# GpSimd's sums of both tiles in one add of 512, and new orders on all engines, in the memory stage of a macaron block

### What does this kernel compute?

```python
# x: (2, 4096, 256) f32; D = 256, 64 quaternions per token
x = x + 0.5 * ffn(layernorm(x))
x = x + memory(layernorm(x))
x = x + 0.5 * ffn(layernorm(x))

def memory(x):
    keys = (x @ Wk.T + bk).reshape(B, L, 64, 4)
    keys = keys / maximum(norm(keys), 1e-12)
    values = (x @ Wv.T + bv).reshape(B, L, 64, 4)
    bound = quat_mul(values, keys)               # 16 products, 12 sums
    memory = cumsum(bound, axis=1)
    retrieved = quat_mul(memory, quat_conj(keys)).reshape(B, L, D)
    retrieved = retrieved / sqrt(positions)
    normed = layernorm(retrieved) * ln_g + ln_b
    return x + (normed @ Wo.T + bo)
```

### What does the change do?

Both tiles' products lie interleaved in one buffer, component by component, so that each of POOL's adds takes both tiles (512 per partition): six adds in a step in place of twelve. Their semaphores are one for both tiles. Readers of a single tile (PE, ACT) take it out with a stride. DVE makes both bind products back to back and stores x one step earlier; PE, POOL and ACT have new orders; the last step's moments are taken by DVE (`bn_stats`).

```diff
-        bhalf = sb("bhalf", [P, 2, 2, D])
-        rhalf = sb("rhalf", [P, 2, 2, D])
-        bound = kact[:, :, :].rearrange("p b (t n) -> p b t n", n=D)
-        ret = sb("ret", [P, 2, 2, D])
+        bprod = xn[:, :, :, :].rearrange("p i t n -> p (i t n)").rearrange("p (c n) -> p c n", n=2 * Q)
+        rprod = gating_buffers[:, :, :].rearrange("p i n -> p (i n)").rearrange("p (c n) -> p c n", n=2 * Q)
+        bhalf = sb("bhalf", [P, 2, 2 * D])
+        rhalf = sb("rhalf", [P, 2, 2 * D])
+        bound = kact[:, :, :]
+        ret = sb("ret", [P, 2, 2 * D])
+
+        def of_tile(rows, b, i):
+            return rows[:, b, :].rearrange("p (c t n) -> p t c n", t=2, n=Q)[:, i, :, :]
...
+        def bind_half(j, b, h):
             s = 2 * j + b
             if h == 0:
+                for i in range(2):
+                    nc.gpsimd.wait_ge(bprod_done[i], s + 1)
+                need(nc.gpsimd, bound_done, s)
+                nc.gpsimd.tensor_tensor(quarters(bhalf[:, 0, :]), picked(bprod, BIND_PLUS), picked(bprod, BIND_MINUS), ALU.subtract)
             else:
+                nc.gpsimd.tensor_tensor(quarters(bhalf[:, 1, :]), picked(bprod, BIND_REST[0]), picked(bprod, BIND_REST[1]),
+                                        ALU.add).then_inc(bhalf_done, 1)
+        def bind_total(j, b):
+            s = 2 * j + b
+            nc.gpsimd.wait_ge(bhalf_done, s + 1)
+            need(nc.gpsimd, after_done[1], s - 1)
+            nc.gpsimd.tensor_tensor(bound[:, b, :], bhalf[:, 0, :], bhalf[:, 1, :], ALU.add).then_inc(bound_done, 1)
...
 # DVE, one step
             bind(*at(j, b, 1), 0)
+            bind(*at(j, b, 1), 1)
         retrieve(j, b, 0)
-        if has(b, 1):
-            bind(*at(j, b, 1), 1)
         if has(b, 2):
             key_sum(j + 1, b)
-        if has(b, -3):
-            store_x(*at(j, b, -3))
+        if has(b, -2):
+            store_x(*at(j, b, -2))
+        retrieve(j, b, 1)
         if behind:
             ln_inverse(*at(j, b, -1))
-        retrieve(j, b, 1)
         if has(b, 2):
             key_inverse(j + 1, b)
...
 # ACT, one step
         if ahead:
             add_normalized(j + 1, b)
+            key_square(j + 1, b)
         if has(b, -1):
             ret_means(*at(j, b, -1))
-        if ahead:
-            key_square(j + 1, b)
...
 # POOL, one step
+                        if has(b, 1):
+                            bind_sums(*at(j, b, 1))      # two halves and the total, 512 each
+                        ret_sums(j, b)                   # likewise
...
 # PE, one step
+                        if has(b, -1):
+                            sum_after(*at(j, b, -1), 1)
+                        sum_upto(j, b, 0)
                         if has(b, 2):
                             transposes(j + 1, b)
                         if has(b, -2):
                             ret_transposes(j - 1, b)
-                        sum_upto(j, b, 0)
-                        if has(b, -1):
-                            sum_after(*at(j, b, -1), 1)
                         if has(b, 2):
                             project_keys(j + 1, b)
                         if last_but_one:
                             warm()
+                        if has(b, 2):
+                            project_values(j + 1, b)
+                        if has(b, -2):
+                            output(j - 1, b)
                         sum_after(j, b, 0)
                         sum_upto(j, b, 1)
                         if last_but_one:
                             next_transposes()
-                        if has(b, 2):
-                            project_values(j + 1, b)
-                        if has(b, -2) and has(b, 2):
-                            output(j - 1, b)
```

More of the change, by code:

```diff
@@ L173, in macaron @@
         n_spread = sb("n_spread", [P, 2, 2, D])
+        last_st = sb("last_st", [P, 2, STAT])
+        last_mv = sb("last_mv", [P, 2, 2])
         n_std = sb("n_std", [P, 2, 2])
@@ L183, in macaron, with components @@
         khat = sb("khat", [P, 2, 2, D])
-        bprod = xn[:, :, :, :].rearrange("p i t (c n) -> p i (t c) n", n=Q)
-        rprod = gating_buffers[:, :, :].rearrange("p i (c n) -> p i c n", n=Q)
-        bhalf = sb("bhalf", [P, 2, 2, D])
-        rhalf = sb("rhalf", [P, 2, 2, D])
-        bound = kact[:, :, :].rearrange("p b (t n) -> p b t n", n=D)
-        ret = sb("ret", [P, 2, 2, D])
+        bprod = xn[:, :, :, :].rearrange("p i t n -> p (i t n)").rearrange("p (c n) -> p c n", n=2 * Q)
[6 more added lines that the diff above has]
+            return rows[:, b, :].rearrange("p (c t n) -> p t c n", t=2, n=Q)[:, i, :, :]
+        def components(ap):
+            return ap.rearrange("p (c n) -> p c n", n=Q)
         normed = sb("normed", [P, 2, D])
@@ L245, in macaron @@
         ffn_sems = [{n: sem(f"f{i}_{n}") for n in FFN_SEMS} for i in range(2)]
-        MEM_SEMS = ["x_st_done", "x_mv_done", "x_moments_done", "x_var_done", "x_power_done", "x_std_done", "x_rstd_done", "x_shift_done", "x_scales_done", "x_gain_done", "mean_done", "squares_done", "std_done", "rstd_done", "xn_done", "T_done", "xnT_done",
+        MEM_SEMS = ["x_st_done", "x_mv_done", "x_moments_done", "x_var_done", "x_power_done", "x_std_done", "x_rstd_done", "x_shift_done", "x_scales_done", "x_gain_done", "mean_done", "squares_done", "last_st_done", "last_mv_done", "std_done", "rstd_done", "xn_done", "T_done", "xnT_done",
                     "res_done", "K_done", "V_done", "ksq_done", "ksum_done", "above_done", "knorm_done",
@@ L252, in for_tiles @@
             return [sem(f"m_{name}{i}_done") for i in range(2)]
-        bprod_done, bhalf_done, bound_done = for_tiles("bprod"), for_tiles("bhalf"), for_tiles("bound")
-        rprod_done, rhalf_done, ret_done = for_tiles("rprod"), for_tiles("rhalf"), for_tiles("ret")
+        bprod_done, rprod_done = for_tiles("bprod"), for_tiles("rprod")
+        bhalf_done, bound_done, rhalf_done, ret_done = (sem(f"m_{name}_done") for name in ("bhalf", "bound", "rhalf", "ret"))
         upto_done, after_done = for_tiles("upto"), for_tiles("after")
@@ L269, in quarters @@
             return ap.rearrange("p (y x n) -> p y x n", y=2, x=2)
-        def bind_half(engine, j, b, i, h):
+        def bind_half(j, b, h):
             s = 2 * j + b
-            p = bprod[:, i, :, :]
             if h == 0:
-                engine.wait_ge(bprod_done[i], s + 1)
-                need(engine, bound_done[i], s)
-                engine.tensor_tensor(quarters(bhalf[:, i, 0, :]), picked(p, BIND_PLUS), picked(p, BIND_MINUS), ALU.subtract)
-            else:
-                engine.tensor_tensor(quarters(bhalf[:, i, 1, :]), picked(p, BIND_REST[0]), picked(p, BIND_REST[1]),
-                                     ALU.add).then_inc(bhalf_done[i], 1)
@@ L291, in ret_half @@
+        def ret_half(j, b, h):
             s = 2 * j + b
-            p = rprod[:, i, :, :]
             if h == 0:
-                engine.wait_ge(rprod_done[i], s + 1)
-                need(engine, ret_done[i], s)
-                engine.tensor_tensor(quarters(rhalf[:, i, 0, :]), picked(p, RET_PLUS), picked(p, RET_MINUS), ALU.subtract)
-            else:
-                engine.tensor_tensor(quarters(rhalf[:, i, 1, :]), picked(p, RET_REST[0]), picked(p, RET_REST[1]),
-                                     ALU.add).then_inc(rhalf_done[i], 1)
@@ L301, in ret_total @@
-        def ret_total(engine, j, b, i):
+                for i in range(2):
+                    nc.gpsimd.wait_ge(rprod_done[i], s + 1)
+                need(nc.gpsimd, ret_done, s)
+                nc.gpsimd.tensor_tensor(quarters(rhalf[:, 0, :]), picked(rprod, RET_PLUS), picked(rprod, RET_MINUS), ALU.subtract)
+            else:
+                nc.gpsimd.tensor_tensor(quarters(rhalf[:, 1, :]), picked(rprod, RET_REST[0]), picked(rprod, RET_REST[1]),
+                                        ALU.add).then_inc(rhalf_done, 1)
@@ L302, in ret_total @@
+        def ret_total(j, b):
             s = 2 * j + b
-            engine.wait_ge(rhalf_done[i], s + 1)
-            need(engine, m["normed_done"], s - 1)
-            engine.tensor_tensor(ret[:, b, i, :], rhalf[:, i, 0, :], rhalf[:, i, 1, :], ALU.add).then_inc(ret_done[i], 1)
+            nc.gpsimd.wait_ge(rhalf_done, s + 1)
+            need(nc.gpsimd, m["normed_done"], s - 1)
+            nc.gpsimd.tensor_tensor(ret[:, b, :], rhalf[:, 0, :], rhalf[:, 1, :], ALU.add).then_inc(ret_done, 1)
         def key_low(engine, ops, e, j, b):
@@ L655, in all_products @@
                     nc.vector.tensor_tensor(
-                        dst[:, i, :, :].rearrange("p (a b) n -> p a b n", a=4),
+                        dst[:, :, i * Q:(i + 1) * Q].rearrange("p (a b) n -> p a b n", a=4),
                         of.rearrange("p (a n) -> p a n", n=Q).unsqueeze(2).to_broadcast([P, 4, 4, Q]),
@@ L664, in bind @@
                     dve.wait_ge(m["V_done"], s + 1)
-                    need(dve, bhalf_done[i], s)
+                    need(dve, bhalf_done, s)
```

(66 more changed lines are left out.)

1 line of the change is left out of this document (removed).

### What did one profiled run look like?

One profiled execution on the slowest core, in us unless ns is written; L12 is line 12 of the kernel. 1 busy time (PEld: TensorE's weight loads), 2 busy tenths in 40 slices (PEclk: granted clock), 3 DMA queues, 4 the chain that ended last, 5 costly groups with the idle time before them and its releaser, 6 DMA issues.

```text
span 629.1 us, 11811 instructions
## 1 busy us (share of the span) xinstructions
PE 604.0 (96%) x3280; PEld 516.2 (82%) x3281; DVE 541.5 (86%) x1008; ACT 475.2 (76%) x1053; POOL 530.0 (84%) x616
## 2 busy tenths in 40 slices
PE   6999999999997899999999999999879999999997
PEld 4878998989876688888888888887658989899896
DVE  6999999998878999999999999999969878788673
ACT  5767676777565798988898988988777777767662
POOL 1779888897847899999999999999927998988863
PEclk9999999999998899999999999999999999999999
DMA  7740000000000000000000000000001122110221
GB/s 240 235 161 2 1 2 0 0 0 2 2 0 1 1 2 0 1 2 0 0 0 0 0 0 0 0 0 2 1 2 34 34 68 68 34 67 33 68 68 67
DMA packets 19283, 18.79 MB, mean 30 GB/s; under 512 B 1328, under 2 KB 19248, under 8 KB 19248
## 3 DMA queue, kind: packets, MB, share of 16 engines
q1 hardware_dynamic: 19248, 18.36, 8.9%
HBM read 9.97 MB, written 8.39 MB: 29 GB/s over the span
## 4 chain that ended last, share of the span: by engine, by line
POOL 28%; PE 26%; issue 13%; ACT 1%; DVE 1%; POOLq 0%
PE bank L1307 13%; PE bank L1355 8%; POOL kact L287 7%; POOL bhalf L280 7%; POOL rhalf L298 6%; POOL ret L305 6%; PE bank L1328 2%; POOL bhalf L278 1%; PE bank L1485 1%; POOL rhalf L296 1%; PE bank L1374 1%; POOL xk_lo L312 0%; ACT xn L825 0%; PE bank L1475 0%; POOLq L35 0%
## 5 line engine op out<-in xcount | busy, mean ns | idle before, releaser
L1440 PE MATMUL bank<-wkv_centred,m_xnT 128*128 128x256 f32 x512 | 123.5, 385 | 3.7 <-DVE khat L649 3.7
L1355 PE MATMUL bank<-wffn,kact 128*128 128x256 f32 x512 | 116.5, 380 | 0.7 <-DVE wkv_centred L403 0.6
L1440 PEld LDWEIGHTS bank<-wkv_centred,m_xnT 128*128 128x128 f32 x512 | 98.6, 194 | 18.8 <-issue 4.7
L1355 PEld LDWEIGHTS bank<-wffn,kact 128*128 128x128 f32 x512 | 95.0, 190 | 13.4 <-DVE wkv_centred L403 1.0
L312 POOL TENSOR_TENSOR xk_lo<-xk,xk_hi 128x1024 fp32r<-128x1024 f32 x30 | 71.1, 2369 | 39.6 <-ACT xk_hi L841 39.6
L1162 POOL TENSOR_TENSOR res<-res,gating_buffers 128x1024 f32 (+1 forms) x31 | 74.7, 2410 | 13.3 <-DVE gating_buffers L453 13.0
L655 DVE TENSOR_TENSOR xn<-bank,khat 128x1024 f32<-128x1024 f32 x64 | 77.9, 1219 | 1.3
L655 DVE TENSOR_TENSOR gating_buffers<-bank,khat 128x1024 f32<-128x1024 f32 x64 | 77.8, 1217 | 0.0
L1155 POOL TENSOR_TENSOR xr_lo<-xr,xr_hi 128x1024 fp32r<-128x1024 f32 x30 | 71.2, 2374 | 1.3
L1485 PE MATMUL bank<-wo_centred,normedT 128*128 128x256 f32 x256 | 65.6, 385 | 2.4 <-ACT normedT L998 1.3
L1307 PE MATMUL bank<-wffn_hi,xr_hi 128*128 128x256 f32 x240 | 67.5, 281 | 0.0
(11 more groups left out here) (143 smaller groups left out, 1580.3 us busy)
## 6 DMA issues: line engine op xcount, KB each, us to landing
res<-x SPq DMA_DIRECT2D x15, 512.0 KB, 4.3
out<-res SPq DMA_DIRECT2D x15, 512.0 KB, 2.9
res<-x SPq DMA_DIRECT2D x2, 256.0 KB, 2.9
out<-res SPq DMA_DIRECT2D x2, 256.0 KB, 2.1
wffn<-w_k SPq DMA_DIRECT2D x1, 256.0 KB, 4.7
wffn<-w_r SPq DMA_DIRECT2D x1, 256.0 KB, 5.7
wo<-w_o SPq DMA_DIRECT2D x1, 256.0 KB, 5.9
wffn<-w_v SPq DMA_DIRECT2D x1, 256.0 KB, 6.2
```

Source lines behind the costliest of these rows:

```text
L1355: last = nc.tensor.matmul(dst[:, i, :], x[:, f, i * P:(i + 1) * P], wffn[:, w, f, :], start=f == 0, stop=f == FC - 1)
L1440: last = nc.tensor.matmul(dst[:, i, :], m_xnT[:, f, i * P:(i + 1) * P], wkv_centred[:, f, col:col + D], start=i == 0 and f == 0, stop=f == ...
```

### How fast was the old version?

| | |
|---|---|
| median of 3 runs | 634.93 us (631.97 to 635.07) |
| profiled execution: time, span | 631.17 us, 629.1 us |
| PE, PEld busy | 96%, 82% |
| DVE, ACT, POOL busy | 86%, 76%, 84% |
| chain that ended last: POOL, PE, issue | 28%, 26%, 13% |
| mean granted clock of PE | 0.993 |

### What happened to the run time?

Run time went up by 8.3%.

The changed kernel takes 686.01 us (684.99 to 688.64) against 634.38 us before: a ratio of 1.083 (95% interval 1.080 to 1.086), 51.6 us slower. Both medians are of four runs; the first run of the changed kernel, 684.99 us, is the profiled one, and the profiled one of before took 631.17 us.

The account below looks back on a forecast made before the run. TensorE's chain with VectorE was to bound the step: 7.7 us work, 1.7 us wait and some 0.2 us for key projections, 9.6 us in place of 8.24 over some 29 steps, 40 us more: 675 us, range 655 to 690.

Parts of the forecast that it names:

- what it expected of less work for GpSimd: Memory stage: six adds of 512 make GpSimd no slower, probably under 8 us a step in place of 8.24.
- "after" alone: Memory stage, TensorE's queue: "after" of tile 1 directly follows the second "upto" and waits for VectorE's product of that sum.
- 7.7 us of TensorE's work: Memory stage: TensorE's real work per step, about 7.7 us, towards which a step could fall with wide adds.
- 1.7 us of the wait: TensorE's standstill per step: 0.39 us until the matmul ends, 1.22 us product, about 0.04 us each way.
- 0.2 us for the key projections behind their transposes: TensorE, per step: some 0.2 us more, as key projections follow their own transposes with less between.
- 8.24 us: Memory stage before the change: length of a step, taken as 140/17 us, nearly twelve GpSimd adds of 733 ns.
- 29 had been counted: Memory stage: some 29 full steps, each taking 9.6 us in place of 8.24.
- the forecast was 40: Memory stage: 40 us more in all, from 9.6 in place of 8.24 us over some 29 full steps.
- mere spacing: TensorE, memory stage: of the 1.43 us per step without a load, about half is only spacing.
- The microsecond that VectorE's moments of the last tile might give back: End of the stage: the last tile's moments on VectorE may give back a microsecond.
- The first half of the reading: Memory stage before the change: GpSimd sets the pace with twelve adds of 256 in a step of 8.24 us.
- The second half: Memory stage: six adds of 512, taken alone, would let the step fall towards TensorE's 7.7 us.

### Why was the prediction right?

It was right in the direction, in the time, 675 us forecast and 686.01 measured, and in the mechanism: the new order makes TensorE stand still in every step until VectorE has made a product. Some of its terms were too small, it left out one cost, and what it expected of less work for GpSimd didn't come.

**The main cause.** In the changed kernel TensorE's queue has nothing to do between the second "upto" of a step (the sum of the tokens up to each) and the work that needs VectorE's answer to it. In the trace it ends the loads of "upto", and "after" (the sum of the tokens behind), the next in the queue, loads 1.79 us later, when VectorE has made the product of that sum (1.22 us). Before, value projections, output product and transposes stood between the two. With the output product alone (1.95 us on TensorE) moved back behind "upto", and the store of x placed to suit it, the kernel took 644.4 us: 41.6 of the 51.6 us were gone, and a step fell from 10.16 to 8.51 us. The order of TensorE alone, put into the kernel before, made that one 722.4 us; it stores x late, which adds a second wait, of TensorE for that store.

The Trainium skill, Perfetto Trace Analysis, section "Tensor Engine Instruction (MATMUL, LD_WEIGHTS)", says that VectorE, ScalarE and GpSimd are strictly first in, first out, that TensorE reorders to a limited degree, in that it can pull weight loads ahead of matmuls in flight, and that the end of a matmul in the trace is estimated. The trace agrees as far as it goes: from 340.61 to 342.40 us no load and no matmul passed the waiting "after". Its start at 342.40 us follows the recorded end of VectorE's product, 342.34, so that this end of the wait doesn't rest on an estimate.

**The wait was read as one tie, and it was three.** The prediction named "after" alone as what waits for VectorE. Moving "after" alone behind the key projections left the step at 10.1 us (696.2 us in all), for the transposes of the normalized values and the key projections hang on the same stretch of VectorE: product, reciprocals and unit keys, 3.11 us from the product's start to the key projections. I had expected 628 us of that move. It is the amount of independent work behind "upto" that counts, not the place of one waiting group.

**The size of the step.** I had 7.7 us of TensorE's work, 1.7 us of the wait and 0.2 us for the key projections behind their transposes, 9.6 in all, in place of 8.24 us. Measured are 7.89, 1.79 and 0.48 us, 10.16 in all, in place of 8.34 us. So a step's growth was put 0.46 us too low (0.19 for TensorE's work, 0.09 for the wait, 0.28 for ScalarE's copy, less 0.10 for the step before). The number of full steps was put too high: 24 take 10.16 us where 29 had been counted, and a few at either end grew by other amounts. From the second key sum of the stage to the last, 30 steps, the changed kernel took 300.5 us where the kernel before took 252.3: 48.2 us more, where the forecast was 40. The rest of the 51.6 us lies ahead of and behind these sums. The step before was short because I had counted steps as instructions in a window (17 in 140 us) instead of taking the distance of two starts. The prediction also called about half of TensorE's 1.43 us per step without a load mere spacing, and then took 7.7 us of work; its own row (0.18 us in eight loads, 41 loads a step) gives 0.93 us, nearly two thirds, and that makes 7.73. The microsecond that VectorE's moments of the last tile might give back was too small to be seen: with them, and the orders of TensorE and ScalarE and the store of x as before, the time was 633.9 us against 634.7.

**Less work for GpSimd gave nothing.** The prediction said that twelve adds of 256 set the step, and that wide adds alone would let it fall towards 7.7 us. With wide adds, and TensorE's order, ScalarE's order and the store of x as before, the kernel took 633.9 us, a ratio of 0.9991 (0.9979 to 1.0003), and a step 8.33 us in place of 8.34, though GpSimd's adds in a step went from twelve of 0.73 to six of 1.28 us. (Recorded times overlap the next add a little: back to back, adds of 256 start 0.69 us apart, at 317.51 and 318.20, and adds of 512 1.22 us apart, at 342.48 and 343.70, so that the work fell from about 8.3 to about 7.3 us.) The first half of the reading fits the trace: before, the chain between 300 and 330 us holds GpSimd's adds and "issue" and no other engine. The second half failed: with the wide adds TensorE has some 87% of the chain (360 to 377 us) and GpSimd none, and the step is as long. TensorE's own work is 7.9 to 8.0 us, so that at most 0.4 us a step could be had. Steps of 8.0 do come, but in turn with steps of up to 8.6, and TensorE's loads wait up to 0.8 us for the retrieve product. Why the average stays at 8.33 us, and whether the shared semaphores or the pairs of bind products take back what the wide adds give, wasn't separated.

**A cost that was not seen.** ScalarE's new order, the squares of the keys ahead of the moments, was not in the sum. With TensorE's order and the store put back but ScalarE's order kept, the kernel took 651.1 us, and 633.9 us with ScalarE's put back too: 17.2 us, since with the new order ScalarE waits 1.02 us a step for the key projections while moments that are ready stand behind. In the changed kernel that wait is 0.6 us a step; ScalarE's order wasn't put back there by itself, so that its share of the 51.6 us isn't shown. The parts don't simply add up: 41.6 us for the output product's place and 17.2 us for ScalarE's order are more than the whole.

**The store of x.** VectorE's largest wait in the changed kernel, 2.35 us a step for the output product, costs next to nothing: the store behind it ends at 340.98 us, and VectorE's next product couldn't begin before "upto" ends at 341.01. With the store one step later that wait was gone and the kernel took 717.8 us, since TensorE's output product then waited for VectorE's store to free its bank.

### What carries over to other kernels?

In a loop where two engines answer one another, look at what stands in the queue between the question and the first thing that needs the answer: independent work belongs there, at least as long as the answer takes, and all that hangs on the same stretch of the other engine has to be counted, not only the first that waits. An engine that is 99% busy (139.13 of 140 us, GpSimd) and has the chain to itself can be relieved for nothing, where others stand at 91% and 90% (VectorE, ScalarE) and a third (TensorE) needs 7.9 to 8.0 us of a step of 8.34; see what the next engine needs before paying for less work on the first. The longest wait in the list may be slack: look whether what follows it could have begun earlier.

### What did the runs show that was not expected?

- GpSimd's add has a fixed part: 733 ns at 256 elements of a partition and 1278 ns at 512, so 0.19 us plus 2.13 ns an element; the subtractions of 1024 that make `xk_lo` in the same traces take 2369 ns, and this sum gives 2.37 us. Halving the number of adds saved 13% of their time, 24 us of GpSimd's busy time over the kernel, and with the other orders as before the kernel was none the faster for it.
- The Trainium skill, GPSIMD Engine Reference, section "Elementwise — side-by-side cycle accounting", has 4497 ns for an add of 2048 on GpSimd. No run here has one of that size. An estimate from the rows of 256 and 512 is 0.19 + 2048 x 0.00213 = 4.55 us: it agrees within 2%.
- The granted clock of TensorE fell for a while in the run with "after" moved, to 0.75 between 200 and 220 us and to 0.83 between 500 and 540 us, where the changed kernel kept 1.00, though a step of both takes the same 10.1 to 10.2 us at full clock. These are means: from 214 to 220 us it was 0.50, the lower of its two levels (1.2 GHz), and from 210 to 214 us before that TensorE's loads had been busy for 0.83 us. The two kernels differ by 10 us in time. What made the clock fall wasn't tried.
